# Two rows of a partition made neighbours in DRAM: states, plain messages and own features of an edge sweep

## The chip, the cores and the metric

The kernel runs on one core of one Trainium2 chip. Its metric is device time in microseconds (us) for the whole launch. The kernel before took 2075.29 us, the median of 3 runs (2074.59 to 2076.79).

## The reference

Inputs are x (100000 nodes by 256 features, float32), 25000 edges with a source and a destination (sorted by destination), an edge weight for each, three 256x256 matrices and three biases. In short:

```
h  = relu(layernorm(x))
g  = gcn(gcn(gcn(h, W1, b1), W2, b2), W3, b3)        # self loops added, norm = dinv[src]*dinv[dst]
x1 = x + g
h1 = relu(layernorm(x1))
out = x1 + h1 @ Wm       # Wm is 256x256, Wm[src, dst] = weight, dropped where src or dst >= 256
```

The kernel uses that aggregation over edges commutes with the product by a matrix: it aggregates three times first and multiplies once by W1·W2·W3. A node without an incoming edge has only its self loop, so its result is relu(layernorm(x)) W123 plus a constant bias. That is the dense part (all nodes). Nodes with an incoming edge (at most 25000) are computed by the edge part, which overwrites their rows of `out`. The last product is only done where an edge lies inside the first 256 nodes; a branch skips it otherwise.

## The kernel before, in words

**Setup** (to about 115 us). TensorE and VectorE build a histogram of destinations; prefix sums over it (lines 594 to 613) give `tab`, 128x7x128 pairs of in-degree and state row of each node. The state row is where the edge sweep will have put the node's state. SyncE stores `tab` as `node_table` in DRAM (after semaphore `s_tab`), and every gather of GpSimd waits for that store. Each of these VectorE operations is followed by a wait for itself (`link`).

**Tiles.** Edges are laid in 200 tiles of 128 lanes (127 edges and one carried lane), in falling order of tile; a step `s` handles two tiles, u = 0 and u = 1, so 100 steps are a pass. Lane p of tile u in step s has row 256·s + 128·u + p in the DRAM tensors `V[1]`, `V[2]` (states after pass 1 and 2, 258 floats a row, 1032 bytes), `plain` (normalised source messages, 258 floats) and `own_x` (raw features of the destination, 256 floats, 1024 bytes). `V[1]`, `plain` and `V[2]` lie one after the other in `states`.

**Passes.** `walk` runs 300 steps and a tail, unrolled by 4 slots, each engine with its own instruction stream and semaphores between them.
- Pass 1 (steps 0 to 99): one step also does one dense block of 512 nodes. GpSimd gathers the node table (`tg`, 2 DMAs) and x rows (`xe`, 4 DMAs of 128 rows; j = 0, 1 sources, 2, 3 destinations). SyncE loads `xin` (512 KB) and `drow` (the destination row, spread to all partitions), and stores `vout` into V[1], `msg` into `plain`, and `osb` into `out` (512 KB). ScalarE's queue stores `xe[:, p, 2:4]` into `own_x`.
- Pass 2 (steps 100 to 199): dense blocks go on up to block 195. GpSimd gathers `msg` from `states` (2 DMAs of 128 rows) by `idx_slots`; SyncE loads `own` from V[1] and stores `vout` into V[2].
- Pass 3 (steps 200 to 299): no dense work. GpSimd gathers `msg` and scatters `osb` to `out` (2 DMAs each a step); SyncE loads `own` from V[2] and `xe[:, p, 2:4]` from `own_x`.

**Order on SyncE.** In each step: wait for `mm_used` and load `xin` (line 342), wait for `S_ready` and load `drow` (347), wait for `vout_ready` and store V (375), in pass 1 wait for `ps_ready` and store `plain` (380), wait for `mm_used` and store `out` (385), then the load of `own` (line 358 and its waits), and in pass 3 the load of `own_x`. All these DMAs are on one queue, q1 in the profile; ScalarE's are q10, GpSimd's q0.

**Indices.** `idx_slots` = min(table entry, `plain_rows`): the source's V row if it has an incoming edge, else the edge's own row in `plain`. `plain_rows` comes from one iota on GpSimd (line 448): T + 256·step + 128·u + partition. The table entry is computed from the rank of the node's last edge by lines 605 to 613.

Of the kernel before, what the change touches and what calls it, by code (L numbers as in the profile page):

```python
# [23 lines left out]
ALU = mybir.AluOpType  # L24
ACT = mybir.ActivationFunctionType

P = 128
# [9 lines left out]
HC = (HI + P - 1) // P  # L37
HALF = HI // 2
PER = P - 1
TILES = 200  # L40
STEPS = TILES // 2
HT = (E + P - 1) // P
R = D + 2
T = TILES * P
SLOTS = 4
RING = 14
BIG = float(1 << 20)
MAGIC = 1.5 * (1 << 23)
# [3 lines left out]
def gnn(nc, x, idx_ends, prev_ends, col_ends, row_ends, dst_nat, src_nat, weight_nat, W1, b1, W2, b2, W3, b3, out):  # L52
    ctx = ExitStack()
    with ctx:
        def sb(name, shape, dt=F32):
            return ctx.enter_context(nc.sbuf_tensor(name, shape, dt))
# [8 lines left out]
        own_x = nc.dram_tensor("own_x", (TILES * P, D), F32).ap()  # L65
# [4 lines left out]
        V = [None, states[0:T, :], states[2 * T:3 * T, :]]  # L70
        plain = states[T:2 * T, :]
# [25 lines left out]
        base = sb("base", [P, 2, HC])  # L97
        tab = sb("tab", [P, HC, P, 2])
        lb = sb("lb", [P, HC, P])
        ta = sb("ta", [P, HC, P])  # L100

        snat = sb("snat", [P, HT], I32)
        pair = sb("pair", [P, 3, HT])
# [16 lines left out]
        plain_rows = sb("plain_rows", [P, STEPS, 2])  # L120
# [27 lines left out]
        xe = sb("xe", [P, SLOTS, 4, D])  # L148
        tg = sb("tg", [P, SLOTS, 2, 2])
        msg = sb("msg", [P, SLOTS, 2, R])  # L150
# [3 lines left out]
        own = sb("own", [P, SLOTS, 2, R])  # L154
        t1 = sb("t1", [P, 2, 2, R])
        vout = sb("vout", [P, SLOTS, 2, R])
# [136 lines left out]
        def back(i, p, lag):  # L293

            return (i if p >= lag else i - 1), (p - lag) % SLOTS

        def wait_past(eng, semaphore, value):

            if not isinstance(value, int) or value > 0:
                eng.wait_ge(semaphore, value)  # L300
# [3 lines left out]
        def in_pass(s, k):  # L304
            return s - (k - 1) * STEPS
# [3 lines left out]
        def _(sp):  # L309
# [19 lines left out]
            def wait(semaphore, value):  # L329

                sp.wait_ge(semaphore, value)
                sp.sem_inc(sp_turn, 1)
# [17 lines left out]
            def load_own(s, i, p, k):  # L350
                s1, rows = s + 1, bass.ds(2 * P * in_pass(s, k), 2 * P)
                stored = 16 * (i - (k - 1) * GS + 1)
                vout_read = s - 3 if k == 2 else 2 * STEPS - 4 + p + 1

                wait(v_st[k - 1][p], stored)
                wait(t1_ready, s1)
                wait(vout_ready, vout_read)
                sp.dma_start(own[:, p, :, :], V[k - 1][rows, :].rearrange("(u p) r -> p u r", p=P))\
                    .then_inc(own_ld[p], 16)

            def load_own_x(s, p):
                free, rows = in_pass(s, 3) + 1, bass.ds(2 * P * in_pass(s, 3), 2 * P)

                wait(ox_st[p], 16 * GS)
                wait(fin_ready, free)
                sp.dma_start(xe[:, p, 2:4, :], own_x[rows, :].rearrange("(u p) r -> p u r", p=P))\
                    .then_inc(xd_ld[p], 16)

            def store(s, p, k, dense):
                row, passed = ROWS * s, 2 * s + 8 + 2  # L370
                if k in (1, 2):
                    edge_row, updated = 2 * P * in_pass(s, k), s + 1
                    rows = bass.ds(edge_row, 2 * P)
                    wait(vout_ready, updated)
                    sp.dma_start(V[k][rows, :].rearrange("(u p) r -> p u r", p=P), vout[:, p, :, :])\
                        .then_inc(v_st[k][p], 16)
                    if k == 1:

                        wait(ps_ready, passed)
                        sp.dma_start(plain[rows, :].rearrange("(u p) r -> p u r", p=P), msg[:, p, :, :])\  # L380
                            .then_inc(plain_st[p], 16)
                if dense:

                    wait(mm_used, passed)
                    sp.dma_start(out[bass.ds(row, ROWS), :].rearrange("(p j) d -> p j d", j=4), osb[:, p, :, :])\
                        .then_inc(o_st[p], 16)
# [18 lines left out]
            with sp.If(n_inside > 0):  # L405
# [15 lines left out]
                with sp.Fori(0, DENSE) as t:  # L421
                    row, added, stored = ROWS * t, t + 1, 16 * (t + 1)
                    rows = out[bass.ds(row, ROWS), :].rearrange("(p j) d -> p j d", j=4)
# [7 lines left out]
        def _(pool):  # L431
# [13 lines left out]
            pool.memset(vout[:, :, :, D:R], 0.0).then_inc(s_mem, 1)  # L445
            pool.iota(iota[:, :], [[1, HALF]], base=0, channel_multiplier=0,
                      allow_small_or_imprecise_dtypes=True).then_inc(s_mem, 1)
            pool.iota(plain_rows[:, :, :], [[2 * P, STEPS], [P, 2]], base=T, channel_multiplier=1,
                      allow_small_or_imprecise_dtypes=True).then_inc(s_mem, 1)
            pool.wait_ge(s_mem, 15)  # L450
            for m in (ident[:, :], scanmat[:, P:2 * P]):
# [88 lines left out]
        def _(dve):  # L540
            v = nc.vector
            count = [0]

            def link(ins):
                count[0] += 1
                ins.then_inc(s_set, 1)
                dve.wait_ge(s_set, count[0])
# [58 lines left out]
                                 base[:, 0, :].rearrange("p (c a) -> p c a", a=1).broadcast_to([P, HC, P]), ALU.add))  # L606
            link(v.tensor_scalar(ta[:, :, :], lb[:, :, :], 1.0 / PER, 0.5 / PER - 0.5, ALU.mult, ALU.add))
            link(v.tensor_scalar(ta[:, :, :], ta[:, :, :], MAGIC, -MAGIC, ALU.add, ALU.add))
            link(v.scalar_tensor_tensor(lb[:, :, :], ta[:, :, :], -float(P + PER), lb[:, :, :], ALU.mult, ALU.add))
            v.tensor_scalar(ta[:, :, :], tab[:, :, :, 0], 1.0, None, ALU.min)  # L610
            link(v.tensor_scalar(lb[:, :, :], lb[:, :, :], float((TILES - 1) * P + 1) - BIG, None, ALU.add))
            link(v.tensor_tensor(ta[:, :, :], ta[:, :, :], lb[:, :, :], ALU.mult))
            v.tensor_scalar(tab[:, :, :, 1], ta[:, :, :], BIG, None, ALU.add).then_inc(s_tab, 1)

# [228 lines left out]
        def _(act):  # L843
# [20 lines left out]
            def copy_row(frm, to):  # L864
                a.activation(to, frm, ACT.Copy).then_inc(carry_ready, 1)  # L865
# [34 lines left out]
            def step(s, i, p, kd):  # L900
                q = p % 2
                (i1, p1), (i2, p2) = back(i, p, 1), back(i, p, 2)
                k, k1, k2 = kd["edge"][0:3]
                hi = 12 if k2 == 1 else 10 if k == 1 else 4 if kd["dense"][0] else 0
                if hi:
                    act.wait_ge(var_ready, s + 1)
                    a.activation(sq[:, q, 0:hi], vv[:, 0:hi], ACT.Sqrt).then_inc(sqrt_ready, 1)  # L907
                if k == 1:

                    act.dma_start(own_x[bass.ds(2 * P * s, 2 * P), :].rearrange("(u p) r -> p u r", p=P),  # L910
                                  xe[:, p, 2:4, :]).then_inc(ox_st[p], 16)
                if kd["first"][1]:

                    wait_past(act, carry_ready, 2 * (s - 1))
                    act.sem_inc(carry_ready, 1)
                    if k2:
                        update(s - 2, i2, p2, q, k2)
                if k1 and not kd["first"][1]:

                    if k1 > 1:  # L920
                        act.wait_ge(v_ld[p1], 32 * (i1 - GS + 1))
                    else:
                        act.wait_ge(norm_done, s + 4)
                    act.wait_ge(ps_ready, 2 * (s - 2) + 8 + 2)
                    copy_row(pse[2 * q + 1][0:1, 0:R], msg[0:1, p1, 0, :])
                if kd["dense"][1]:
                    evac(s - 1, p1 % 2, 0)
                    evac(s - 1, p1 % 2, 1)
                if kd["dense"][0] and k != 1:
                    normalise(s, p, q)  # L930
                if k2 == 3:

                    act.wait_ge(ttp_ready, 2 * in_pass(s - 2, 3) + 1)

                    wait_past(act, fin_mm, in_pass(s - 2, 3))
                    a.activation(tT[:, 0:DC * P], tp[0][:, 0:DC * P], ACT.Copy).then_inc(tT0_ready, 1)
                if k1:
                    if kd["first"][1] and k1 > 1:
                        act.wait_ge(v_ld[p1], 32 * (i1 - GS + 1))
                    if kd["first"][1] and k1 == 1:  # L940
                        act.wait_ge(norm_done, s + 4)
                    act.wait_ge(ps_ready, 2 * (s - 1) + 8 + 1)
                    copy_row(pse[2 * (p1 % 2)][0:1, 0:R], msg[0:1, p1, 1, :])
                if kd["dense"][0] and k == 1:
                    normalise(s, p, q)
                if k == 1:

                    wait_past(act, plain_st[p], 16 * i)
                    act.wait_ge(t1_ready, s + 1)
                    act.wait_ge(nb_ready, s + 1)  # L950
                    for j in range(4):
                        to = msg[:, p, j, 0:D] if j < 2 else hd[:, p, j - 2, 0:D]
                        a.activation(to, xe[:, p, j, :], ACT.Relu, scale=rs[:, q, 4 + j:5 + j], bias=nb[:, q, 4 + j:5 + j])  # L953
                    a.activation(msg[:, p, :, D], rs[:, q, 8:10], ACT.Copy).then_inc(norm_done, 1)
                if k2 in (1, 2) and not kd["first"][1]:
                    update(s - 2, i2, p2, q, k2)
# [243 lines left out]
```

## Time and profile before

| | |
|---|---|
| median of 3 runs | 2075.29 us (2074.59 to 2076.79) |
| the profiled execution | 2086.2 us, its span 2084.5 us |
| mean granted TensorE clock | 0.961 of full |
| DMA packets, bytes | 347420, 560.20 MB |
| PE, DVE, ACT, POOL busy share | 83%, 76%, 60%, 56% |

PE is TensorE, PEld its weight loads, DVE VectorE, ACT ScalarE, POOL GpSimd, SPq SyncE's queue. The span is made of setup (to about 115 us), pass 1 (to about 940 us), pass 2 (to about 1510 us) and pass 3. Shares over the whole span mix these, so the rows below are taken by pass. A DMA share above 1 says that packets overlapped on the 16 DMA engines.

### The profile page before, as it was taken

The page shows a single profiled execution, that of the slowest core. Times are in us where ns is not written, and L with a number is a line of the kernel's source. Part 1 is how long each engine was busy: PE and PEld are TensorE (multiplying, and loading weights), DVE is VectorE, ACT ScalarE, POOL GpSimd, SP SyncE. Part 2 cuts the span into 40 slices and gives each one's busy share as a digit, 9 for nine tenths or more (in the row PEclk, how much of TensorE's full clock was granted, in tenths as well). Part 3 has the DMA queues.
Part 4 walks back from the last instruction along what each step waited for, and adds up shares of the span by engine and source line. Part 5 has one row for each costly group of instructions (what it writes and reads, how often), then busy time and mean ns, then how long its engine had stood idle before and what let it go on. Part 6 is the DMA issues. An engine that isn't in the chain of part 4 may idle for free.

```text
span 2084.5 us, 44805 instructions
## 1 busy us (share of the span) xinstructions
PE 1739.3 (83%) x8540; PEld 1360.7 (65%) x8540; DVE 1574.8 (76%) x6394; ACT 1248.3 (60%) x3076; POOL 1170.4 (56%) x1222
## 2 busy tenths in 40 slices
PE   8957778778778877876999999999958888888886
PEld 3346666566656666655888887888846667666665
DVE  9968888888888888885888888888835555555554
ACT  0057888888888888885788877888732222222221
POOL 0067777767777776723333332333337777777775
PEclk9979999999998999998999999999989999999999
DMA  1069999999999999998999999999977777777774
GB/s 27 0 174 303 323 305 316 308 316 303 318 315 307 312 312 305 306 302 243 329 343 336 332 329 331 337 336 337 336 213 218 215 216 218 215 220 220 221 221 133
DMA packets 347420, 560.20 MB, mean 269 GB/s; under 512 B 45509, under 2 KB 265325, under 8 KB 347378
## 3 DMA queue, kind: packets, MB, share of 16 engines
q1 hardware_dynamic: 265490, 405.44, 63.9%
q0 software_dynamic: 54400, 128.11, 20.0%
q10 hardware_dynamic: 27488, 26.23, 4.0%
q14 instruction: 32, 0.26, 0.0%
q8 instruction: 10, 0.16, 0.0%
HBM read 328.01 MB, written 235.25 MB: 270 GB/s over the span
## 4 chain that ended last, share of the span: by engine, by line
DMA 30%; DVE 20%; PE 16%; issue 12%; POOL 11%; ACT 7%; SPq 2%; DVEq 1%; ACTq 0%; POOLq 0%
DMA xin<-in_x 24%; POOL msg L462 6%; POOL out L505 5%; DVE st L645 5%; DMA msg<-states,idx_slots 4%; PE bank L1056 4%; DVE osb L632 4%; PE bank L1073 3%; ACT xn L889 2%; PE bank L1002 2%; DVE st L649 2%; PE bank L1003 2%; DVE t L793 2%; PE bank L1117 1%; ACT msg L953 1%
## 5 line engine op out<-in xcount | busy, mean ns | idle before, releaser
L1056 PE MATMUL bank<-W,hT 128*128 128x256 f32 x3136 | 766.4, 389 | 0.0
L1056 PEld LDWEIGHTS bank<-W,hT 128*128 128x128 f32 x3136 | 613.6, 196 | 94.4 <-issue 2.7
L462 POOL DMA_INDIRECT msg<-states,idx_slots x400 | 388.3, 971 | 503.6 <-PE bank L1073 343.5
L1073 PE MATMUL bank<-msg,S 128*128 128x258 f32 x1200 | 386.9, 405 | 168.4 <-ACT msg L865 121.5
L865 ACT ACTIVATE msg<-bank 1x258 f32<-1x258 f32 x597 | 221.1, 370 | 389.1 <-DMA msg<-states,idx_slots 227.0
L462 POOL DMA_INDIRECT xe<-in_x,idx_ends_sb x400 | 378.8, 947 | 121.9 <-issue 113.3
L889 ACT ACTIVATE xn<-xin,nb,rs 128x256 f32<-128x256 f32 x784 | 406.4, 589 | 59.0 <-DVE nb L724 55.8
L1073 PEld LDWEIGHTS bank<-msg,S 128*128 128x128 f32 x1200 | 214.2, 196 | 247.7 <-issue 130.0
L645 DVE BATCH_NORM_STATS2 st<-xin 128x6 f32<-128x256 f32 x784 | 275.0, 413 | 127.5 <-DMA xin<-in_x 126.6
L462 POOL DMA_INDIRECT tg<-node_table,idx_ends_sb x200 | 189.5, 947 | 210.5 <-DMA node_table<-tab 108.0
L632 DVE TENSOR_TENSOR osb<-bank,xin 128x512 f32<-128x512 f32 x392 | 269.5, 688 | 38.0 <-PE bank L1056 33.0
L793 DVE TENSOR_TENSOR t<-bank,own 128x257 f32<-128x257 f32 x400 | 159.2, 419 | 149.4 <-ACT msg L865 147.4
L1045 PE MATMUL bank<-ident,xn 128*128 128x128 f32 x1568 | 210.1, 277 | 63.7 <-ACT xn L889 63.7
L1045 PEld LDWEIGHTS bank<-ident,xn 128*128 128x128 f32 x1568 | 178.1, 142 | 113.4 <-issue 98.1
L505 POOL DMA_INDIRECT out<-osb,scat x200 | 208.9, 1045 | 67.0 <-issue 52.4
L1117 PE MATMUL bank<-W,tT 128*128 128x256 f32 x800 | 209.7, 385 | 0.1
L898 ACT ACTIVATE hT<-bank 128x512 f32<-128x512 f32 x392 | 205.9, 572 | 0.4 <-issue 0.3
L879 ACT ACTIVATE vout<-t,inv 128x257 f32<-128x257 f32 x400 | 178.6, 494 | 2.5 <-DVE t L790 2.5
L1117 PEld LDWEIGHTS bank<-W,tT 128*128 128x128 f32 x800 | 154.3, 193 | 23.5 <-issue 0.3
L1052 PE MATMUL bank<-bias_rhs,ones_b 128*128 128x512 bf16 x392 | 152.0, 388 | 0.0
L649 DVE BATCH_NORM_STATS2 st<-xe 128x6 f32<-128x256 f32 x400 | 138.8, 409 | 16.3 <-DMA xe<-in_x,idx_ends_sb 16.3
L907 ACT ACTIVATE sq<-vv 128x12 f32<-128x12 f32 (+2 forms) x196 | 40.4, 206 | 142.0 <-DVE vv L677 141.2
(130 smaller groups left out, 1975.0 us busy)
## 6 DMA issues: line engine op xcount, KB each, us to landing
xin<-in_x SPq DMA_DIRECT2D x196, 512.0 KB
out<-osb SPq DMA_DIRECT2D x196, 512.0 KB
states<-vout SPq DMA_DIRECT2D x200, 258.0 KB
own<-states SPq DMA_DIRECT2D x200, 258.0 KB
drow<-in_row_ends SPq DMA_DIRECT2D x300, 128.0 KB
states<-msg SPq DMA_DIRECT2D x100, 258.0 KB, 8.6
own_x<-xe ACTq DMA_DIRECT2D x100, 256.0 KB
xe<-own_x SPq DMA_DIRECT2D x100, 256.0 KB, 3.5
```

The costliest lines, as they stand in the source:

```text
L462: pool.indirect_dma_start(out=to, out_offset=None, in_=table, in_offset=bass.IndirectOffsetOnAxis(ap=index, axis=0), bounds_check=bound, o ...
L505: pool.indirect_dma_start(out=out, out_offset=bass.IndirectOffsetOnAxis(ap=scat[:, p, u:u + 1], axis=0), in_=osb[:, p, u, :], in_offset=No ...
L632: v.tensor_tensor(osb[:, p, 2 * k:2 * k + 2, :], mm[k][:, :].rearrange("p (j d) -> p j d", j=2), xin[:, p, 2 * k:2 * k + 2, :], ALU.add).t ...
L645: last = v.bn_stats(st[:, j, :], xin[:, p, j, :])
L793: last = v.tensor_tensor(t1[:, q, u, 0:D + 1], ps, own[:, p, u, 0:D + 1], ALU.add)
L865: a.activation(to, frm, ACT.Copy).then_inc(carry_ready, 1)
L889: last = a.activation(xn[:, q, j, :], xin[:, p, j, :], ACT.Relu, scale=rs[:, q, j:j + 1], bias=nb[:, q, j:j + 1])
L898: a.activation(hT[:, q, k, :], tp[k][:, :], ACT.Relu).then_inc(hT_ready, 1)
L1045: last = t.transpose(tp[k][:, o:o + P], xn[:, q, 2 * k + j, c * P:(c + 1) * P], ident[:, :])
L1056: last = t.matmul(mm[k][:, j * D:(j + 1) * D], hT[:, q, k, o:o + P], W123[:, c, :], start=False, stop=j == 1 and c == DC - 1)
L1073: t.matmul(pse[2 * q + u][:, 0:R], S[:, p, u, :], msg[:, p, u, :], start=True, stop=True)\
L1117: t.matmul(mm[q][:, u * D:(u + 1) * D], tT[:, o:o + P], W123[:, c, :], start=c == 0, stop=False)
```

## The change

The two rows that a partition handles in a step become neighbours: row 256·s + 2·p + u in place of 256·s + 128·u + p. Five DRAM views change from `(u p)` to `(p u)`, `plain_rows` follows, and the table's row formula gets the tile's parity (`half` is the step number counted from the end, `lb` is doubled and corrected), with four more VectorE operations in setup and 3584 bytes more SBUF a partition. SBUF-side tiles, the gathers, all semaphores and the order of instructions stay.

```
+        half = sb("half", [P, HC, P])
-                sp.dma_start(own[:, p, :, :], V[k - 1][rows, :].rearrange("(u p) r -> p u r", p=P))\
+                sp.dma_start(own[:, p, :, :], V[k - 1][rows, :].rearrange("(p u) r -> p u r", p=P))\
-                sp.dma_start(xe[:, p, 2:4, :], own_x[rows, :].rearrange("(u p) r -> p u r", p=P))\
+                sp.dma_start(xe[:, p, 2:4, :], own_x[rows, :].rearrange("(p u) r -> p u r", p=P))\
-                    sp.dma_start(V[k][rows, :].rearrange("(u p) r -> p u r", p=P), vout[:, p, :, :])\
+                    sp.dma_start(V[k][rows, :].rearrange("(p u) r -> p u r", p=P), vout[:, p, :, :])\
-                        sp.dma_start(plain[rows, :].rearrange("(u p) r -> p u r", p=P), msg[:, p, :, :])\
+                        sp.dma_start(plain[rows, :].rearrange("(p u) r -> p u r", p=P), msg[:, p, :, :])\
-            pool.iota(plain_rows[:, :, :], [[2 * P, STEPS], [P, 2]], base=T, channel_multiplier=1,
+            pool.iota(plain_rows[:, :, :], [[2 * P, STEPS], [1, 2]], base=T, channel_multiplier=2,
...
+            v.tensor_scalar(half[:, :, :], ta[:, :, :], 0.5, -0.25, ALU.mult, ALU.add)
+            link(v.tensor_scalar(lb[:, :, :], lb[:, :, :], 2.0, None, ALU.mult))
+            link(v.tensor_scalar(half[:, :, :], half[:, :, :], MAGIC, -MAGIC, ALU.add, ALU.add))
             link(v.scalar_tensor_tensor(lb[:, :, :], ta[:, :, :], -float(P + PER), lb[:, :, :], ALU.mult, ALU.add))
+            link(v.scalar_tensor_tensor(lb[:, :, :], half[:, :, :], -float(2 * PER), lb[:, :, :], ALU.mult, ALU.add))
-            link(v.tensor_scalar(lb[:, :, :], lb[:, :, :], float((TILES - 1) * P + 1) - BIG, None, ALU.add))
+            link(v.tensor_scalar(lb[:, :, :], lb[:, :, :], float((STEPS - 1) * 2 * P + 3) - BIG, None, ALU.add))
...
-                    act.dma_start(own_x[bass.ds(2 * P * s, 2 * P), :].rearrange("(u p) r -> p u r", p=P),
+                    act.dma_start(own_x[bass.ds(2 * P * s, 2 * P), :].rearrange("(p u) r -> p u r", p=P),
```

## Rows read from the trace of the kernel before

**Rows 1.** Busy time by stretch, four stretches; columns as in the first line.

```profile
core 0: us, PE busy (x) PEld busy (x) DVE busy (x) ACT busy (x) POOL busy (x), PEclk, DMA share, GB/s
200.00:400.00 200.00, 159.90 (x756) 123.11 (x757) 173.97 (x758) 169.28 (x404) 144.93 (x153) 0.97 1.05 315
1100.00:1300.00 200.00, 195.87 (x1019) 163.75 (x1017) 172.23 (x678) 158.64 (x404) 65.09 (x68) 1.00 1.03 331
1800.00:2000.00 200.00, 165.65 (x844) 134.99 (x843) 108.59 (x385) 43.17 (x115) 153.52 (x153) 1.00 0.73 220
```

**Rows 2.** Waits, 200 to 900 us: who waited for whom: us, times, longest.

```profile
DVE st L645 <- DMA xin<-in_x: 80.4, 65, 3.6
```

**Rows 3.** Chain of waits, 500 to 550 us: start us, us, what.

```profile
521.13 11.74 DMA xin<-in_x
```

**Rows 4.** DMA view, 200 to 900 us: packets; queues (packets, MB, share); issues (count, KB).

```profile
DMA packets 131388, 218.29 MB, mean 312 GB/s; under 512 B 19651, under 2 KB 97783, under 8 KB 131381
q1 hardware_dynamic: 85180, 149.05, 73.9%
q0 software_dynamic: 22537, 46.37, 20.1%
q10 hardware_dynamic: 23664, 22.81, 10.2%
xin<-in_x SPq DMA_DIRECT2D x87, 512.0 KB
```

**Rows 5.** DMA view, 1000 to 1450 us.

```profile
DMA packets 81666, 150.33 MB, mean 334 GB/s; under 512 B 8538, under 2 KB 57279, under 8 KB 81662
q1 hardware_dynamic: 74325, 130.09, 88.3%
q0 software_dynamic: 7337, 20.19, 15.3%
xin<-in_x SPq DMA_DIRECT2D x76, 512.0 KB
```

**Rows 6.** DMA view, 1600 to 2000 us.

```profile
DMA packets 66688, 87.24 MB, mean 218 GB/s; under 512 B 8463, under 2 KB 57037, under 8 KB 66685
q1 hardware_dynamic: 52188, 49.89, 41.7%
q0 software_dynamic: 14497, 37.32, 30.6%
xe<-own_x SPq DMA_DIRECT2D x76, 256.0 KB, 3.5
```

**Rows 7.** DMA view, 2064 to 2072 us, little traffic.

```profile
DMA packets 240, 0.58 MB, mean 73 GB/s; under 512 B 79, under 2 KB 79, under 8 KB 239
q0 software_dynamic: 239, 0.56, 20.4%
```

**Rows 8.** Waits, 1000 to 1450 us.

```profile
PE bank L1073 <- ACT msg L865: 9.3, 16, 1.0
```

**Rows 9.** Groups by line: busy us, mean ns of one, idle before.

```profile
L462 POOL DMA_INDIRECT msg<-states,idx_slots x400 | 388.3, 971 | 503.6 <-PE bank L1073 343.5 <-issue 116.5 <-DMA states<-msg 43.3
L505 POOL DMA_INDIRECT out<-osb,scat x200 | 208.9, 1045 | 67.0 <-issue 52.4 <-PE bank L1073 7.3 <-DVE osb L745 7.3
```

**Rows 10.** Chain of waits, 1800 to 1840 us.

```profile
1817.03 0.30 issue
1817.33 3.70 DMA msg<-states,idx_slots
```

**Rows 11.** Chain of waits, setup's end.

```profile
104.42 0.64 DVE ta L608
105.08 1.10 DVE lb L609
...
108.53 0.64 DVE tab L613
109.63 3.74 DMA node_table<-tab
```

## The prediction

> **What bounds the kernel now.** I read the table of busy time by stretch first, since shares over the whole span mix three passes; then the waits of each pass; then the chain of waits inside a pass; then the DMA view of the same stretches.
>
> Pass 1, about 805 us: 87 `xin` loads in 700 us [rows 4] are 8.05 us a step, for 100 steps. No engine is full: VectorE is busy 174 of 200 us, TensorE 160, ScalarE 169, but the DMA share is 1.05 [rows 1]. VectorE's one large wait is for `xin`, 80.4 us in 700, at 65 steps [rows 2], and the chain runs through an `xin` load that needed 11.74 us to land [rows 3], far more than a step. So the 16 DMA engines set pass 1. Without that wait a step would be 8.05 - 80.4/87 = 7.1 us, VectorE's own pace: the floor for what faster transfers can do here, 92 us for 100 steps.
>
> Pass 2, about 570 us: 76 loads in 450 us are 5.9 us a step [rows 5]. The DMA share is 1.03, but TensorE is busy 195.9 of 200 us at full granted clock [rows 1], and the largest of its waits that I name, 9.3 us in 450, is for ScalarE's carry row [rows 8]. TensorE sets pass 2.
>
> Pass 3, about 525 us: 76 loads in 400 us are 5.26 us a step [rows 6]. GpSimd issues two gathers and two scatters a step, of 0.971 and 1.045 us [rows 9], each followed by 0.30 us of issue [rows 10]: 2 x 1.271 + 2 x 1.345 = 5.23 us. GpSimd's issuing sets pass 3. The DMA share is only 0.73 [rows 1].
>
> **The change part by part.** First, setup. Four VectorE operations on 128x896 are added between the ranks and the store of the table. Three are of the kind of lines 608 and 613 (0.64 us in the chain) and one of the kind of line 609 (1.10 us) [rows 11]; with the gap to the next one (104.42 to 105.08 is 0.66, 105.08 to 106.21 is 1.13) they are 3 x 0.65 + 1.13 = 3.1 us. The chain goes through these lines into the 3.74 us store of the table, and the gathers, all of TensorE's passes and SyncE's loads stand behind it, so nothing hides them: +3.1 us. The iota has as many elements as before: 0. The other constant of line 611 costs nothing.
>
> Second, transfers. A partition's two rows are contiguous on both sides now, so one packet of 2064 (or 2048) bytes should stand where two of 1032 (1024) stood. That such a view merges is seen in `xin`, four rows of 1024 bytes by `(p j)`: of 131388 packets 33598 are over 2 KB [rows 4], and 87 loads and 87 stores of 128 packets of 4 KB are 22272 of them. Bytes stay. In pass 1 the stores of V, `plain` and `own_x` lose 3 x 128 = 384 packets a step; in pass 2 the store and the load of V 256; in pass 3 the loads of `own` and `own_x` 256. SyncE and ScalarE issue as many DMAs as before, in the same order.
>
> What does a packet cost beside its bytes? The trace has no 2 KB packet, so I bound it by fitting time = a + b x bytes:
> - Quiet against busy queue: q10 carries only 1 KB stores in pass 1, 10.2% of 16 x 700 us over 87 x 256 = 22272 packets, 51.3 ns each [rows 4]. In the tail q0 has 160 data packets of some 3500 bytes in 20.4% of 16 x 8 us = 26.1 us, 163 ns each [rows 7]. So b = 0.0451 and a = 5 ns.
> - Both in pass 3: q1's 49.89 MB are some 48600 packets of 1027 bytes, 41.7% of 6400 us, 54.9 ns each; q0 is left with some 9640 data packets of 3870 bytes and 30.6%, 203 ns each [rows 6]. a = 1 ns.
> - Totals over 512 bytes, pass 2 against pass 3: 73128a + 150.33 MB x b = 103.6% of 7200 us, 58225a + 87.24 MB x b = 72.3% of 6400 us [rows 5, 6]: a = 19 ns.
> - Pass 1 against pass 3 in the same way: 111737a + 218.29 MB x b = 104.2% of 11200 us [rows 4, 6]: a = -3 ns. That is the lower end; a longer packet may well wait longer for memory.
>
> I take 9 ns, near the mean of the first three (8). In pass 1 that frees 384 x 9 / 16 = 216 ns a step, 21.6 us in 100 steps, all of it on the path as long as the step stays above 7.1 us (8.05 - 0.22 = 7.83). From a = -3 to 19 it is +7 to -46 us.
>
> The first value can be set beside the Trainium skill, "DMA: Bandwidth & Descriptors", section "Why small descriptors are slow (HBM only)": some 3 cycles of overhead a packet on top of one for each 32 bytes. By it a pair of 1032-byte packets takes 72 cycles and one of 2064 takes 68, 5.6% less; at 51.3 ns a packet that would be 384 x 2 x 51.3 x 0.056 / 16 = 0.14 us a step and 14 us in pass 1, by estimate.
>
> Pass 2: 144 ns of DMA time a step goes too, but TensorE covers it. TensorE's idle time is 4.1 of 200 us [rows 1], 12 us in the pass, most of it short waits that don't hang on transfers. I take -2 us, with 0 and -12 as the ends. If TensorE's cover were gone, the 144 ns would be 14 us.
>
> Pass 3: 5.23 of 5.26 us is issuing on GpSimd, so 256 packets fewer give 0. A gather's landing (3.70 us [rows 10]) comes into the chain only now and then; end values +4 and -3 us. Handovers between passes wait for the last stores of V and `plain`: -1 us.
>
> The gathers keep their packets, but lanes of one gather now read every other row of `plain`. No row shows what that costs; I take 0 with the cover of TensorE in pass 2 and of GpSimd in pass 3. Cover gone, the gather's packets are 15.3% of the DMA time in pass 2 [rows 5], and a tenth more on them would be 0.1 us a step, 10 us in the pass.
>
> **The sum**, against the profiled execution of 2086.2 us: +3.1 - 21.6 - 2 - 1 = -21.5, so 2064.7. That execution lies 10.9 us above the median of 2075.3; by the same ratio (0.9897) the median becomes 2054.
>
> **The rivals.**
> - *Bytes, not packets, set pass 1.* Memory takes so many bytes and the packets' overhead hides in the waiting. For it: a packet costs only 1 ns in pass 3, -3 between passes 1 and 3, and pass 1 and 2 run at 315 and 331 GB/s [rows 1], not far apart. Against: pass 2 moves more a second with fewer packets to the byte. Then only setup is left: 2075.3 + 3.1 = 2078.4. The Trainium skill has a rule of this kind ("DMA: Bandwidth & Descriptors", "Specifications"): from 512 bytes on a transfer is at line rate. By it rows of 1032 bytes had nothing to gain.
> - *Slower: longer packets hold up the gathers.* An engine serves its queues in turn; a gather's packet on q0 then stands behind one of 2064 bytes in place of 1032, 45 ns longer. With some 3 packets an engine and gather, 0.14 us more to land. In pass 3 the chain takes a gather's landing once in about 4 steps [rows 10], 25 x 0.14 = 3.5 us. With setup and no gain in pass 1 that is 2075.3 + 6.6 = 2082. Against: GpSimd's issuing has the slack of that. It decides only if pass 1 gives under 2.5 us, that is under 1 ns a packet.
> - *Neighbouring rows help memory as well.* [...] If all of `xin`'s waits go, pass 1 falls by 92 us at most; a third of that, 31 us, on top of the forecast gives 2023.
> - *It doesn't merge* (two packets as before): setup alone, 2078.4. The count of packets would tell; `xin` speaks against it.
>
> **How the numbers follow.** Forecast (packets pay in pass 1, 2030 to 2071): 0.70. More than that, below 2030: 0.06. Bytes rule, or no merge, 2071 to 2079: 0.15. Slower by gathers, above 2079.5: 0.09. Under 0.2% (4 us) this kernel's measurement can't be told from no change, so setup's +3.1 alone counts as the same. Faster 0.76, same 0.15, slower 0.09. The range from 2031 to 2079 leaves out less than 2 in 10; that of the forecast alone is 2038 to 2066.
>
> **What would show it.** Packets: 179200 of 1 KB in DMAs from SyncE and ScalarE become 89600, the total some 257800. Pass 1's step falls from 8.05 to some 7.8 us and VectorE's wait for `xin` from 80 to some 60 us in 700; its DMA share stays near 1. Steps of pass 2 and 3 stay at 5.9 and 5.26 us. The table's store begins 3.1 us later. I am wrong if pass 1 keeps its 8.05 us with the packets merged (bytes), if pass 3 grows (gathers), or if pass 2 moves by more than 12 us (then TensorE was not its bound).

## The result and the profile after

The changed kernel took 2018.69 us (median of 4, 2014.52 to 2022.81) beside 2076.04 us for the kernel before (4 runs, 2074.59 to 2085.72): ratio 0.9714, 95% interval 0.9678 to 0.9750. I had forecast 2054 us and a range of 2031 to 2079. The direction was right, the gain more than twice as large, and the range too high. The profiled execution took 2019.09 us, its span 2017.4. The profiled execution of the kernel before, 2086.2 us, lies 10 us above its median and this one at its own, so differences between the two traces come out some 10 us larger in all than the gain of 57.4 us by the medians.

Busy time by stretch of the changed kernel (columns as in [rows 1]):

```profile
200.00:400.00 200.00, 164.54 (x802) 126.11 (x801) 185.83 (x801) 177.98 (x429) 151.41 (x160) 0.99 1.04 333
1100.00:1300.00 200.00, 199.50 (x1060) 171.61 (x1059) 179.97 (x705) 166.42 (x424) 67.44 (x71) 1.00 1.02 348
1800.00:2000.00 200.00, 165.53 (x840) 135.43 (x841) 107.41 (x379) 42.78 (x114) 153.95 (x151) 0.99 0.68 210
```

Against [rows 1], pass 1 went from 315 to 333 GB/s and pass 2 from 331 to 348, and both did more instructions in 200 us (TensorE 756 to 802, and 1019 to 1060). Pass 3 did as many instructions as before. The DMA share stays at or above 1 in the first two.

DMA view of the changed kernel, 200 to 850 us (pass 1):

```profile
DMA packets 97096, 216.27 MB, mean 333 GB/s; under 512 B 19412, under 2 KB 30547, under 8 KB 97090
q1 hardware_dynamic: 62376, 147.72, 72.1%
q0 software_dynamic: 22186, 45.68, 21.3%
q10 hardware_dynamic: 12528, 22.81, 9.5%
xin<-in_x SPq DMA_DIRECT2D x87, 512.0 KB
```

The same 87 steps need 650 us in place of the 700 of [rows 4], with 97096 packets in place of 131388. The page counts 257820 packets in the whole launch and the same 560.20 MB, so the rows merged as the diff says. Now look at q1: 73.9% of 16 x 700 us was 8277 us for 149.05 MB, which is 8203 us for the 147.72 MB of this trace; 72.1% of 16 x 650 us is 7498. That is 705 us less, for 87 x 256 = 22272 packets fewer: 32 ns a packet, where I had 9. As a fixed cost of a packet that would be more than half of the 51 ns that a whole 1 KB packet took on q10 [rows 4].

Waits of the changed kernel in the same stretch (us, times, longest):

```profile
DVE st L654 <- DMA xe<-in_x,idx_ends_sb: 18.2, 18, 2.7
DVE st L650 <- DMA xin<-in_x: 13.3, 24, 1.9
```

VectorE's wait for `xin` fell from 80.4 us [rows 2] to 13.3, and another wait, for the gathers of x rows, stands beside it. One more wait fell, and it fits the gain better. GpSimd may gather into a slot of `xe` only when the store of `own_x` from that slot, four steps earlier, has landed. The kernel before (200 to 900 us) and the changed one (200 to 850 us):

```profile
POOL tg L462 <- DMA own_x<-xe: 43.6, 28, 3.9
POOL tg L463 <- DMA own_x<-xe: 2.4, 8, 0.3
```

43.6 us over 87 steps are 0.50 us a step. Pass 1 became shorter by 0.48 us a step (47.5 us over 99, below). The wait for `xin` fell by more than was gained.

The passes can be timed by two marks in each trace, the stores of `own_x` (the first and the last are in pass 1) and the loads of it (pass 3). Lines of the view by tile: duration in ns (lowest, median, highest), first and last start in us. The kernel before:

```profile
L910 ACTq DMA_DIRECT2D own_x<-xe x100: 378/384/472, 127.3 to 921.5; - x100
L366 SPq DMA_DIRECT2D xe<-own_x x100: 368/373/395, 1533.3 to 2055.6; - x100
```

The changed kernel:

```profile
L915 ACTq DMA_DIRECT2D own_x<-xe x100: 337/343/411, 129.2 to 875.9; - x100
L367 SPq DMA_DIRECT2D xe<-own_x x100: 327/333/339, 1466.0 to 1987.7; - x100
```

Pass 1 from first to last store: 794.2 to 746.7, -47.5 us. From there to the first load, pass 2 and its handovers: 611.8 to 590.1, -21.7 us. Pass 3: 522.3 to 521.7, -0.6. Start: +1.9. Together that is -67.9 us, beside -67.1 between the spans (the tail behind the last load is 0.8 us longer). Setup itself shows in the chain of waits of the changed kernel:

```profile
107.54 1.10 DVE lb L614
109.86 1.10 DVE ta L617
112.08 3.73 DMA node_table<-tab
```

The table's store begins at 112.08 in place of 109.63 [rows 11]: +2.45 us, where I had 3.1.

### The profile page after: what moved, and what is told of

Same layout as the page of the kernel before. It is cut to its first block, busy times and chain, and to the rows that moved or that the text cites. A ratio compares the mean times of both kernels' runs of the same rounds, so it can differ in the third digit from the quotient of the medians.

```text
span 2017.4 us, 44809 instructions
## 1 busy us (share of the span) xinstructions
PE 1710.4 (85%) x8540; PEld 1350.7 (67%) x8540; DVE 1582.6 (78%) x6398; ACT 1246.6 (62%) x3076; POOL 1176.5 (58%) x1222
## 2 busy tenths in 40 slices
DMA packets 257820, 560.20 MB, mean 278 GB/s; under 512 B 45509, under 2 KB 86125, under 8 KB 257778
## 4 chain that ended last, share of the span: by engine, by line
PE 30%; POOL 19%; DMA 17%; issue 13%; DVE 12%; ACT 7%; SPq 1%; ACTq 0%; DVEq 0%; POOLq 0%
PE bank L1061 13%; DMA xin<-in_x 6%; POOL msg L463 5%; POOL xe L463 5%; PE bank L1078 5%; POOL out L506 5%; DMA msg<-states,idx_slots 5%; DMA xe<-in_x,idx_ends_sb 4%; PE bank L1050 3%; POOL tg L463 3%; ACT xn L894 2%; PE bank L1007 2%; DVE osb L637 2%; DVE st L650 2%; PE bank L1122 2%
## 5 line engine op out<-in xcount | busy, mean ns | idle before, releaser
L1061 PE MATMUL bank<-W,hT 128*128 128x256 f32 x3136 | 751.1, 383 | 0.0
L1061 PEld LDWEIGHTS bank<-W,hT 128*128 128x128 f32 x3136 | 603.6, 192 | 89.2 <-issue 1.1
L1078 PE MATMUL bank<-msg,S 128*128 128x258 f32 x1200 | 378.9, 398 | 109.3 <-ACT msg L870 67.1
L704 DVE TENSOR_TENSOR S<-drow,col_sb 128x256 f32<-128x256 int32 x300 | 119.8, 399 | 6.6 <-DMA drow<-in_row_ends 6.6
```

Source lines behind the costliest of these rows:

```text
L1061: last = t.matmul(mm[k][:, j * D:(j + 1) * D], hT[:, q, k, o:o + P], W123[:, c, :], start=False, stop=j == 1 and c == DC - 1)
L1078: t.matmul(pse[2 * q + u][:, 0:R], S[:, p, u, :], msg[:, p, u, :], start=True, stop=True)\
```

## The experiments

The sets of runs came to several chips, and the kernel before is not equally fast on them: 2042.5, 2045.3, 2064.4, 2062.8 and 2087.7 us in the five sets. So a ratio is always to the kernel before in its own set. "Pass 1" and "pass 2" below are the two spans defined above, from each kernel's own trace. The kernels that start with e_ are described one by one behind the table. A row of `states` is called even here when it starts at a multiple of 32 bytes and is a multiple of 32 bytes long (264, 272 or 320 floats), and an end of a store is called ragged when it is at no such multiple.

| kernel | median us | ratio (95%) | pass 1 | pass 2 |
|---|---|---|---|---|
| before, first profile | 2076.0 | 1 | 794.2 | 611.8 |
| changed, first profile | 2018.7 | 0.971 (0.968 to 0.975) | 746.7 | 590.1 |
| e_apart | 2093.4 | 1.026 (1.023 to 1.029) | 794.6 | 617.0 |
| e_ownx | 2047.1 | 1.001 (0.998 to 1.004) | 770.2 | 604.0 |
| e_xin1k | 2027.3 | 0.993 (0.991 to 0.995) | 745.9 | 598.4 |
| e_nobias_before | 2038.3 | 0.999 (0.997 to 1.001) | 762.6 | 593.2 |
| after_again | 2014.4 | 0.985 (0.981 to 0.988) | 745.4 | 589.1 |
| e_store_apart | 2099.1 | 1.026 (1.023 to 1.029) | 799.3 | 611.8 |
| e_wide272_before | 2005.6 | 0.980 (0.977 to 0.983) | 744.0 | 583.0 |
| e_wide320_before | 2019.7 | 0.986 (0.982 to 0.989) | 744.3 | 596.3 |
| before_again | 2062.4 | 1.000 (0.997 to 1.002) | 771.5 | 604.3 |
| e_wide264_before | 2008.2 | 0.974 (0.971 to 0.976) | 745.5 | 586.0 |
| e_wide272_after | 2011.9 | 0.975 (0.973 to 0.977) | 744.5 | 585.2 |
| e_own_apart | 2014.5 | 0.977 (0.974 to 0.979) | 745.3 | 591.1 |
| e_wide260_before | 2019.0 | 0.978 (0.974 to 0.982) | 746.9 | 588.6 |
| e_ragged_ownx | 2008.5 | 0.974 (0.970 to 0.977) | 745.1 | 585.1 |
| e_wide272_nobias | 2000.6 | 0.969 (0.966 to 0.973) | 744.3 | 576.9 |
| e_wide272_pairs | 2009.3 | 0.975 (0.971 to 0.979) | 745.3 | 584.3 |
| e_inner_start | 2067.2 | 0.990 (0.987 to 0.993) | 750.3 | 592.5 |
| e_inner_shift | 2207.9 | 1.058 (1.054 to 1.061) | 764.0 | 602.7 |

**Neighbours in DRAM, packets of one row.**

```
# changed kernel, each of the tiles vout, msg, own (R + 2) and xe (D + 2)
-        vout = sb("vout", [P, SLOTS, 2, R])
+        vout = sb("vout", [P, SLOTS, 2, R + 2])[:, :, :, 0:R]
```

> The changed kernel with two unused floats behind each row of the SBUF tiles vout, msg, own and xe: a partition's rows stay neighbours in DRAM, but not in SBUF, so every packet should be of one row again (packets about 347400 in place of 257820). Theory 'packets' (each packet costs time beside its bytes, wherever it points): the gain of 57 us goes, and setup's +2.5 us stays: 2074 to 2082 us. Theory 'memory' (two neighbouring rows are easier on DRAM, the count of packets does not matter): 2015 to 2025 us. A value in between splits the gain between the two in its proportion.

It is 2.6% slower than before. The page counts 347420 packets again. So the new layout by itself is worth less than nothing, and theory "memory" as I had put it falls. "Packets" does not explain it either: it had the kernel before plus setup, 0.1% more, and not 2.6%.

**Only own_x, and xin in small packets.**

```
# kernel before; e_ownx
-   own_x[...].rearrange("(u p) r -> p u r", p=P)        # store and load
+   own_x[...].rearrange("(p u) r -> p u r", p=P)
# changed kernel; e_xin1k
-        xin = sb("xin", [P, SLOTS, 4, D])
+        xin = sb("xin", [P, SLOTS, 4, D + 2])[:, :, :, 0:D]
```

> The kernel before with only the two views of own_x changed (128 packets a step fewer in pass 1, on ScalarE's queue, and 128 fewer in pass 3; pass 2 and setup as before). Theory 'packets': a third of pass 1's gain of 47.5 us, 12 to 18 us less, so 2058 to 2064 us, pass 2 unchanged at 612 us between the last own_x store and the first own_x load, pass 3 unchanged. Theory 'memory, through states only' (the gathers' or V's layout does it): 2072 to 2077 us.

> The changed kernel with two unused floats behind each row of the SBUF tile xin: the same 512 KB are read from the same place, in 512 packets of 1 KB in place of 128 of 4 KB, in passes 1 and 2 (384 more a step, as many as the change takes out of pass 1; DRAM addresses and their order unchanged). Theory 'packets': pass 1 loses again what it gained or more, 7.5 to 8.0 us a step, and pass 2 too: 2065 to 2110 us. Theory 'memory': 2015 to 2025 us, as DRAM sees the same run of bytes.

Both speak against packets. `own_x` went from 256 packets a step to 128 (12800 packets of stores and 12800 of loads fewer) and the ratio is 1.001. The kernel with `xin` in quarters got 75264 packets back, and pass 1 did not move (745.9 us); pass 2 is 9.3 us longer than in after_again (on another chip), that is 0.097 us a step or, over 384 packets and 16 engines, 4 ns a packet (an estimate: the changed kernel was not run on this chip). The difference between `own_x` and the rows of `states` is that an `own_x` row is 1024 bytes and starts at a multiple of 1024, while one of `states` is 1032 bytes and starts anywhere on a multiple of 8.

**Is TensorE the bound of pass 2?**

```
# kernel before; e_nobias_before (the next products start their sums themselves)
-                t.matmul(mm[k][:, :], ones_b[:, :], bias_rhs[:, :], start=True, stop=False)
-                                        start=False, stop=j == 1 and c == DC - 1)
+                                        start=c == 0, stop=c == DC - 1)
```

> The kernel before without the bias product of the dense part (line 1052, left out: 392 matmuls, 0.39 us busy each step and half, some 0.43 to 0.78 us of TensorE a step in passes 1 and 2; nodes without an incoming edge miss their bias). If TensorE's work sets pass 2 in the kernel before, pass 2 falls from 5.92 to 5.5 us a step or less, and the kernel to 2035 us or less. If the DMA engines set pass 2 too (TensorE only looks full), pass 2 stays within 0.1 us of 5.92 and the kernel at 2066 to 2077 us. Pass 1 has slack on TensorE by both: unchanged.

The kernel before took 2042.5 us on this chip and not 2075, so the two times forecast have to be read as a gain of 40 us or none. The ratio 0.999 is none. The trace has 10.8 us less in pass 2 than e_ownx on the same chip, whose profiled execution was 7.5 us above its median, and 0.43 us a step would be 40. TensorE had at most a part in it.

**Even rows in place of merged packets.**

```
# kernel before; 260, 264, 272 or 320 floats (TensorE and ScalarE still use the first 258: [..., 0:R])
+RP = 272
-        states = nc.dram_tensor("states", (3 * T, R), F32).ap()
+        states = nc.dram_tensor("states", (3 * T, RP), F32).ap()
-        msg = sb("msg", [P, SLOTS, 2, R])                 # own and vout as well
+        msg = sb("msg", [P, SLOTS, 2, RP])
```

> The kernel before (two rows of a partition 128 apart, packets not merged) with rows of states 272 floats wide in place of 258 in DRAM and in the SBUF tiles, stored, loaded and gathered whole: 1088 bytes, so every row starts at a multiple of 64 bytes; 5.4% more bytes in those transfers, the same count of packets. Theory 'ragged rows' (a 1032-byte row starts and ends inside a 64-byte piece of DRAM, and each packet pays for its two ends; merging halves the ends): faster than before by 1 to 3%, with pass 1 and pass 2 shorter. Theory 'packets' (what counts is how many): 0 to 1% slower than before.

> The same with rows of 320 floats (1280 bytes, every row starts at a multiple of 256 bytes; 24% more bytes in the transfers of states, 5% more in pass 1 as a whole, 10% in pass 2). Theory 'ragged rows' with pieces of 64 bytes: worse than the one of 272 floats by the bytes, about 1 to 3% slower than that one. With pieces of 256 bytes: better than or level with the one of 272. Theory 'packets': slower than before by 2 to 6%.

> The changed kernel once more, beside its own runs of the kernel before. In the first set of experiments the kernel before took 2042.5 us on its chip, not 2075, so the gain has to be measured again here. If the change's 2.9% does not depend on the chip: ratio 0.968 to 0.975. If the gain is memory waits that this chip has fewer of: 0.98 to 0.995 (the kernel with xin in 1 KB packets, changed otherwise, stood at 0.993).

This is the run that decides. The kernel before with nothing merged and nothing moved, only its rows made 1088 bytes long, took 2005.6 us, 9 us less than the changed kernel on the same chip, although it moves 570.24 MB. Waits in its pass 1 (200 to 850 us):

```profile
DVE st L650 <- DMA xe<-in_x,idx_ends_sb: 33.3, 47, 2.0
```

There is no wait for `xin` any more. Its queues in that stretch:

```profile
DMA packets 130298, 219.18 MB, mean 337 GB/s; under 512 B 19395, under 2 KB 96930, under 8 KB 130292
q1 hardware_dynamic: 84652, 150.81, 66.5%
```

q1 took 66.5% of 10400 us, 6916 us for 150.81 MB, less than the changed kernel's 7498 for 147.72, with 22276 packets more. The changed kernel on this chip, after_again, needed 67.7% for 147.94 MB. GpSimd's wait for `own_x` is gone here too, and a store of `plain` lands 4.5 us after its issue, where it took 8.6 in the kernel before (first profile). Rows of 1280 bytes bring pass 1 as far (744.3); their bytes cost 13 us in pass 2. So multiples of 256 bring nothing beyond those of 64 in pass 1, and cost bytes.

**Stores or loads.**

```
# changed kernel; e_store_apart: vout and msg padded; e_own_apart: own padded
-        own = sb("own", [P, SLOTS, 2, R])
+        own = sb("own", [P, SLOTS, 2, R + 2])[:, :, :, 0:R]
```

> The changed kernel with two unused floats behind each row of vout and msg only: the stores of V and plain go out as packets of one row (1032 bytes) to neighbouring rows, while own_x and the load of own stay merged. The kernel with all four tiles so was 2.6% slower than before. Theory 'stores' (the cost is in writing ragged neighbouring rows as separate packets): most of that comes back, 1 to 3% slower than before. Theory 'loads' (reading V row by row costs): within 1% of the changed kernel.

> The changed kernel with two unused floats behind each row of own only: the loads of V go row by row (1032 bytes), the stores stay merged. Theory 'stores': nothing, within 0.3% of the changed kernel (0.9845 beside before). Theory 'loads cost as well': pass 2 longer by 10 us or more, ratio 0.99 or above.

It is the stores. With them in single rows the whole loss is there (1.026, as with all four tiles), with the loads in single rows nothing that shows is lost (2014.5 us beside 2014.4 of after_again on another chip; pass 1 is 745.3 beside 745.4, pass 2 591.1 beside 589.1). The waits of e_store_apart, 200 to 850 us, show the old picture and somewhat more of it (98.2 and 73.7 us in the kernel before, same stretch):

```profile
PE bank L1078 <- ACT msg L870: 104.3, 74, 4.5
DVE st L650 <- DMA xin<-in_x: 83.9, 62, 3.9
```

**How even must a row be, and does merging add to it?**

> The kernel before with a profile of its own on this chip, where its median has been 2042 to 2045 us and not 2075. If the difference lies in DMA waits of pass 1: the time between the first and the last own_x store is some 760 to 765 us in place of 794, passes 2 and 3 as in the first profile (612 and 522 us). If the whole chip is quicker, all passes are shorter in proportion. Ratio 1.00 by all.

> The kernel before with rows of states 264 floats wide (1056 bytes, so every row starts at a multiple of 32 bytes, every second one at a multiple of 64; 2.3% more bytes in those transfers). Theory 'ragged rows' with pieces of 64 bytes: half of the rows still share a piece with a neighbour, so ratio 0.985 to 0.995 (the 272-float rows gave 0.980). With pieces of 32 bytes: as the 272-float rows or better, 0.976 to 0.982. Not about raggedness at all: 1.00.

> The changed kernel with rows of states 272 floats wide, so both at once: packets merged (2176 bytes) and every row at a multiple of 64 bytes. If raggedness is all there is to gain: level with the 272-float rows alone (ratio 0.980), or 2.5 us behind by setup. If the count of packets counts beside it: 0.970 to 0.977, with pass 2 shorter than 583 us.

> The kernel before with rows of states 260 floats wide (1040 bytes: every row starts at a multiple of 16 bytes, every second one at a multiple of 32, every fourth at one of 64; the rows leave no gap). Rows of 264 and 272 floats took 2008 and 2006 us. If what counts is pieces of 32 bytes, half of the rows share a piece with a neighbour here: between, 2020 to 2045 us. If a multiple of 16 bytes is enough: 2002 to 2010 us. If only multiples of 32 help and half do not count: as the kernel before, over 2040 us. The stores' waits show in VectorE's wait for xin in pass 1 (0 with 264 and 272, 57 to 80 us before).

This set came to yet another chip, where the kernel before takes 2064.4 us, between the two. Where the chips differ is in pass 1 and a little in pass 2 of the kernel before (771.5 and 604.3 here, 794.2 and 611.8 in the first profile); pass 3 takes 521 to 522 us on both. With even rows pass 1 is 744.0 to 745.5 us on the three chips tried, so what varies with the chip is the price of uneven stores. Rows of 264 floats do as well as 272 within 3 us, so multiples of 32 bytes are enough. Those of 260 (multiples of 16) leave 35.1 us of waits for `xin` in 650 us of pass 1 and make the passes little longer, 746.9 and 588.6; their 2019.0 us are some 10 more than the two kernels with 272 floats on the same chip (2008.5 and 2009.3, below). Merging on top of even rows gives nothing: 744.5 and 585.2, beside 745.5 and 586.0 of e_wide264_before on the same chip, with setup's 2.45 us to pay. Its ratio of 0.975 lies in the range that was forecast for a gain by packets, but e_wide264_before has 0.974, so it is the price of uneven stores on this chip that makes both ratios low.

**A dose on own_x.**

```
# e_wide272_before, and
-        own_x = nc.dram_tensor("own_x", (TILES * P, D), F32).ap()
+        own_x = nc.dram_tensor("own_x", (TILES * P, R), F32).ap()[:, 0:D]
```

> The kernel before with 272-float rows in states, and own_x laid at a pitch of 1032 bytes in DRAM: the same 256 packets of 1024 bytes a step on ScalarE's queue, 8 bytes of gap between rows, but a start that is a multiple of 64 only for every eighth row. A clean dose of raggedness with bytes and packets unchanged; the same kernel without it took 2006 us. Theory 'ragged stores': pass 1 longer by a third to a half of what the change won there, 10 to 30 us, 2015 to 2035 us in all, pass 2 unchanged at 583 us. If only stores whose neighbour is written in the same piece cost (states has no gap, own_x has one): smaller. Theory 'packets': 2005 to 2008 us.

A miss: 2008.5 us, below the forecast 2015 to 2035. q1 took 69.4% of pass 1 (200 to 850 us) where e_wide272_before, on another chip, has 66.5%, so the other stores went slower if anything, but VectorE's wait for `xin` is only 1.4 us and GpSimd's for `own_x` 1.2. With GpSimd at the bound (below) pass 1 may have room for a dose of this size; or a gap of 8 bytes makes it milder. This run doesn't tell which.

**What bounds pass 2, and do packets or issues count now?**

```
# e_wide272_pairs, from e_wide272_before: drow for steps p and p + 1 by one DMA
-                if k:
-                    wait(S_ready, s1)
-                    sp.dma_start(drow[:, p, :], row_ends[:, bass.ds(edge_row, 2 * P)].broadcast_to([P, 2 * P]))
+                if k and p % 2 == 0:
+                    wait(S_ready, s + 2)
+                    sp.dma_start(drow[:, p:p + 2, :].rearrange("p a e -> p (a e)"),
+                                 row_ends[:, bass.ds(edge_row, 4 * P)].broadcast_to([P, 4 * P]))
```

> The kernel before with 272-float rows and without the bias product of the dense part (left out: 392 matmuls). In the kernel before, dropping it changed nothing beyond the measurement (ratio 0.9988), so TensorE did not set pass 2 there. If TensorE sets pass 2 once the stores are smooth: pass 2 falls from 583 us to 545 to 565 us, the kernel to 1970 to 1990 us. If another chain does: within 5 us of 2006.

> The kernel before with 272-float rows and the destination rows drow loaded for two steps by one DMA (256 KB in 128 packets of 2 KB in place of 256 of 1 KB; 150 DMAs and 19200 packets fewer, 150 SyncE issues fewer). If packets or SyncE's issues cost anything now: 2 to 10 us less than 2006. If pass 1 is VectorE's and pass 2 TensorE's: 2004 to 2008 us.

Without the bias product pass 2 falls from 583.0 to 576.9 us (584.3 and 585.1 in the two other kernels on this chip), 0.06 to 0.08 us a step, less than half of the 18 us that I had put as the least for a full TensorE. Loading `drow` in pairs changes nothing that shows: 2009.3 us (2004.05 to 2015.16) beside 2008.5 of e_ragged_ownx on the same chip.

**Ragged, or shared.** The last pair keeps the 1032-byte stores and takes away what two stores write in common. It changes one thing more: the gathers read whole rows of 1088 bytes.

```
# kernel before, rows of 272 floats in DRAM; start: off = 0, shift: off = 2 floats; written short
-   V[k][rows, :] ... vout[:, p, :, :]
+   V[k][rows, off:off + 258] ... vout[:, p, :, 0:258]     # plain and the load of own alike
```

> The kernel before with a pitch of 1088 bytes in states, but only the 258 floats of a row (1032 bytes, from the row's start) stored and loaded; the gathers take whole rows. The 14 floats behind each row are written once with zeros during setup, which makes setup longer by an amount that means nothing here: only the passes are compared, from the first to the last own_x store (pass 1) and from there to the first own_x load (pass 2). A store starts at a multiple of 64 bytes and ends 8 bytes into a piece that no other store touches. Smooth rows had 745 and 583 us, the kernel before 771 to 794 and 604 to 612. Theory 'shared pieces' (two stores write into the same piece of DRAM, which costs): 745 and 583. Theory 'ragged ends' (a part of a piece written costs by itself): between, 750 to 775 and 588 to 605, as one end of two is ragged.

> The same with the 258 floats 8 bytes into the row of 1088: a store starts 8 and ends 16 bytes into a piece of 64 (and of 32), so both ends are ragged, and no piece is shared between two stores. Setup longer as in the other. Theory 'shared pieces': 745 and 583 us for passes 1 and 2, no wait of VectorE for xin. Theory 'ragged ends': as the kernel before, 765 to 794 and 600 to 612, and VectorE's wait for xin at 50 us or more in 650 us of pass 1.

Marks in the trace of e_inner_start:

```profile
L923 ACTq DMA_DIRECT2D own_x<-xe x100: 378/383/472, 168.3 to 918.6; - x100
L378 SPq DMA_DIRECT2D xe<-own_x x100: 367/373/379, 1511.1 to 2036.6; - x100
```

and of e_inner_shift:

```profile
L927 ACTq DMA_DIRECT2D own_x<-xe x100: 378/383/469, 289.3 to 1053.3; - x100
L382 SPq DMA_DIRECT2D xe<-own_x x100: 368/373/378, 1656.0 to 2179.6; - x100
```

The first store of `own_x` is at 127.3 us in the kernel before, so the filling cost 41 and 162 us. Less those, the kernels took 2026 and 2046 us, beside 2087.7 of the kernel before on that chip and 2005.6 for even rows (on another, but steady within 4 us over chips). The passes say the same: 750.3 and 592.5 us with one ragged end, 764.0 and 602.7 with two, 744.0 and 583.0 with none. VectorE's waits for `xin` are 36.0 and 53.5 us in 650 us of pass 1. That is as theory 'ragged ends' had it, but for 1 us in pass 1 of the second. So at the same pitch and with the same gathers, ragged ends alone cost 20 us and 40 us (of the stores: the loads of V, ragged here as well, cost nothing that shows in e_own_apart). Theory 'shared pieces' as the whole cause is refuted.

Of the 82 us between even rows and the kernel before on that chip 41 are left, and what makes them up is open. The kernel before has fewer ragged ends a row, not more: at a pitch of 1032 bytes three boundaries of four lie off a multiple of 32, which is 1.5 ends a row against 2 in e_inner_shift. Three other things differ: two stores write into the same piece of DRAM, the pitch, and in passes 2 and 3 the length of the gathered rows. For sharing speaks e_store_apart: it has the kernel before's rows and pitch, but one partition stores two neighbours one after the other, and it is 54 us slower. Against it speaks e_wide260_before: each of its rows has one ragged end, and shares that piece with its neighbour, yet it lost only some 10 us, no more than e_inner_start, which shares nothing (these two on different chips). Nor do such prices simply add up, because pass 1 hides a slower store until GpSimd has to wait for it (below).

## Why the prediction was wrong, by its own steps

- **Setup, +3.1 us.** Held: +2.45 us to the table's store, 1.9 to the first store of `own_x`.
- **Merging.** Held: 257820 packets, where I had some 257800.
- **Transfers set pass 1.** Held in part. Transfers made the pass longer than its floor, but the wait that I took for the sign, VectorE's for `xin`, is a poor measure: e_wide260_before still has 35.1 us of it in 650 and a pass of 746.9 us. GpSimd's wait for the store of `own_x`, both of its gathers together, goes with the pass from kernel to kernel. In 650 us of pass 1 it is 43.0 us in the kernel before (pass 1 794.2), 19.6 in before_again (771.5), 15.2 in e_inner_shift (764.0), 3.0 in e_inner_start (750.3), 2.7 in the changed kernel (746.7) and none in e_wide272_before (744.0).
- **The price, 9 ns a packet, 21.6 us.** This term failed, in kind and in size. Pass 1 gave 47.5 us, and e_xin1k puts a packet of a load at 4 ns in pass 2 and nothing in pass 1. What left was not the packet but its ragged ends: e_wide272_before keeps every packet and wins more. A packet of 2064 bytes has one such end for two rows, where two packets of 1032 have three on average. My four fits of a to 1 KB and 4 KB packets mixed stores into `states` with all others, and their spread, -3 to 19 ns, should have said that a price of one kind does not describe them. q10, on which the "quiet" fit rests, held only even 1024-byte rows.
- **The floor of pass 1, 7.1 us from VectorE's own pace.** Failed. The floor is GpSimd: six gathers a step, each some 0.946 us (the mean for `xe` in the changed kernel; 0.957 for `tg`) and 0.30 of issue, are 6 x 1.25 = 7.5 us. The changed kernel's pass 1 is 746.7 / 99 = 7.54 us a step, and the kernels with even rows 7.52 to 7.53. I summed GpSimd's issues for pass 3 and not for pass 1; there the row of the kernel before had GpSimd busy 144.93 us of 200 without them [rows 1]. The chain of waits of the changed kernel, 500 to 550 us, now names it:

```profile
by line: POOL xe L463 27.8%; issue 20.5%; DMA xin<-in_x 15.9%; POOL tg L463 14.2%; DMA xe<-in_x,idx_ends_sb 13.6%; ACT xn L894 3.1%; DVE st L650 2.7%; DVE st L654 2.6%; DVE osb L637 2.6%; ACT msg L958 2.0%; ACT hd L958 2.0%; DVE S L704 0.8%
```

- **TensorE sets pass 2, so -2 us.** Failed: -21.7 us, beyond the 12 by which I had said this step would stand refuted. TensorE's busy time went from 195.9 to 199.5 us in 200, 2% more, while it did 4% more matmuls, so a part of what the row called busy was slack. Its one named wait, 9.3 us in 450, was too weak a witness for a bound. Two kernels without the bias product agree: 6 to 11 us less, where a bound by TensorE asked for 18 to 40. In place of my -2 us stands that slow stores held pass 2 too: even rows take it to 583.0 us with every packet kept. Which wait they lengthened there no run shows, and what bounds pass 2 now I can't name; TensorE has a part in it, and so have transfers, as rows of 1280 bytes cost 13 us there.
- **Pass 3, 0.** Held: 522.3 to 521.7 us, as the sum of GpSimd's issuing had it.
- **The rivals.** "Bytes, not packets" was right that packets don't count and wrong that nothing else does: bytes went up by 10 MB in e_wide272_before. The rule of the Trainium skill beside it ("DMA: Bandwidth & Descriptors", "Specifications"), that from 512 bytes on a transfer is at line rate, fits `own_x` and `xin`, where more bytes to a packet brought nothing or 4 ns, and not the stores of 1032 bytes. "Neighbouring rows help memory" was wrong: neighbours without merging are slower (e_apart). It had 0.06, and its number, 2023, was the nearest of all, which is luck: it came from a third of the waits for `xin`.

The Trainium skill has a nearer rule ("DMA: Bandwidth & Descriptors", "How a descriptor splits into AXI transactions"): a transfer is cut at multiples of 256 bytes, and a start off such a multiple costs beats. By it rows at multiples of 32 should lose something against multiples of 256. None of it shows here: pitches of 1056, 1088 and 1280 bytes all give a pass 1 of 744 to 746 us, though with GpSimd at the floor a small loss would be hidden. And loads of V in single rows, which have more ragged ends, cost nothing that shows (e_own_apart), while such stores do.

## What to carry to other kernels

Before merging small rows, look at their length: if a stored row's length or start is no multiple of 32 bytes, pad it to the next one. That took one constant and a few slices here and won more than the merged layout (2005.6 us for rows of 272 floats beside 2014.4 on the same chip; the fastest kernel of this study that leaves nothing out). A wait for a load can be the price of stores in the same queues, so price transfers by kind and direction, not by one fit over all. And sum up the issues of every engine in every pass before naming a floor, then ask which wait holds that engine; a busy share of 98% is not yet a bound.

## What the runs showed of the hardware that I had not expected

- A store of 1032 bytes beside a neighbour of the same kind costs much more than one of 1056 or 1088: 2.0% of the whole kernel in one set and 2.6% in another (e_wide272_before, e_wide264_before), and the amount differs from chip to chip. The kernel before took 2042 to 2088 us over the chips, kernels with even rows of 264 or 272 floats 2005 to 2012.
- The worst order of all was two neighbouring 1032-byte rows stored by one partition as packets of their own: 2099.1 us beside 2045.3 on the same chip.
- For even rows half the packets were worth nothing that could be measured: 25600 fewer for `own_x`, ratio 1.001; with these, 89600 fewer in e_wide272_after, 2011.9 us with setup's 2.45 us in it, beside 2008.2 of e_wide264_before on the same chip.
